# An attention matrix split over two PSUM banks and two engines, and a rearranged last tile

**Profile.** How to read it: one execution, slowest core, us unless ns; L and a number is a source line. 1 busy time by engine, 2 the same in 40 slices (tenths; PEclk the granted TensorE clock), 3 DMA queues, 4 the chain that set the end, 5 groups by cost and what they waited for, 6 DMA issues and landing times.

```text
span 476.2 us, 7468 instructions
## 1 busy us (share of the span) xinstructions
PE 455.2 (96%) x2334; PEld 373.0 (78%) x2334; DVE 340.1 (71%) x604; ACT 214.2 (45%) x415; POOL 278.9 (59%) x328
## 2 busy tenths in 40 slices
PE   4997999999999999999999999999999999999996
PEld 2765788878877678888878878888788888888884
DVE  5779888886799946655665888888778762755553
ACT  4763222222687744555542222222166652655552
POOL 2467544441799713887773344444368980678872
DMA  7701111100222410233442111110100000133333
GB/s 249 283 24 44 38 45 34 42 22 1 88 86 71 156 44 23 103 120 132 134 140 82 46 44 44 45 44 24 44 1 0 1 1 1 45 134 129 124 124 111
DMA packets 19400, 34.81 MB, mean 73 GB/s; under 512 B 2572, under 2 KB 2600, under 8 KB 19368
## 3 DMA queue, kind: packets, MB, share of 16 engines
q1 hardware_dynamic: 19352, 34.38, 21.6%
q10 hardware_dynamic: 16, 0.00, 0.0%
HBM read 25.99 MB, written 8.39 MB: 72 GB/s over the span
## 4 chain that ended last, share of the span: by engine, by line
PE 75%; DVE 11%; POOL 5%; ACT 4%; issue 3%; DVEq 1%; DMA 1%; ACTq 0%; POOLq 0%
PE PS L1088 20%; PE PS L1090 19%; PE PS L1089 19%; PE PS L1094 8%; PE PS L1306 6%; DVE zT_low L899 2%; PE PS L1259 2%; DVE z L698 1%; ACT z L659 1%; DVE ek_low L887 1%; DVE colbuf L895 1%; POOL rstd L355 1%; POOL eq L360 1%; DVE q_max L730 1%; POOL ek_low L430 1%
## 5 line engine op out<-in xcount | busy, mean ns | idle before, releaser
L659 ACT ACTIVATE z<-PS,filmB,filmA 128x128 f32<-128x128 f32 x128 | 48.1, 456 | 50.8 <-PE PS L1094 50.7
L365 POOL TENSOR_TENSOR exp_q<-exp_q,rq 128x512 f32<-128x512 f32 x26 | 27.3, 1050 | 67.7 <-DVE rq L738 67.7
L404 POOL TENSOR_TENSOR z_low<-z,z_high 128x512 fp32r<-128x512 f32 x32 | 45.6, 1431 | 27.4 <-ACT z_high L578 27.4
L1088 PE MATMUL PS<-Wo_high,ek_high 128*128 128x512 f32 x128 | 53.0, 414 | 1.5 <-POOL ek_low L430 0.8
L516 ACT ACTIVATE exp_q<-eq 128x512 f32<-128x512 f32 (+1 forms) x32 | 20.2, 631 | 71.8 <-PE PS L1094 49.3
L1006 DVE TENSOR_TENSOR z<-PS,z 128x512 f32<-128x512 f32 x32 | 22.1, 690 | 40.5 <-PE PS L1090 40.5
L1088 PE MATMUL PS<-ek_high,z_high 128*128 128x512 f32 x128 | 50.8, 397 | 0.0
L1088 PE MATMUL PS<-Wk_high,zT_high 128*128 128x512 f32 x120 | 50.5, 421 | 0.1
L1090 PE MATMUL PS<-Wo_high,ek_low 128*128 128x512 f32 x128 | 50.3, 393 | 0.0
L1089 PE MATMUL PS<-Wo_low,ek_high 128*128 128x512 f32 x128 | 50.0, 391 | 0.0
L1090 PE MATMUL PS<-ek_high,z_low 128*128 128x512 f32 x128 | 50.0, 390 | 0.0
(11 more groups left out here) (149 smaller groups left out, 1053.0 us busy)
## 6 DMA issues: line engine op xcount, KB each, us to landing
xs<-in_x SPq DMA_DIRECT2D x62, 256.0 KB, 2.5
out<-z SPq DMA_DIRECT2D x32, 256.0 KB, 2.0
z<-in_L_cond_film_emb_W SPq DMA_DIRECT2D x16, 256.0 KB, 2.5
k<-in_L_cond_Wk SPq DMA_DIRECT2D x4, 256.0 KB, 4.9
k<-in_L_cond_Wq SPq DMA_DIRECT2D x4, 256.0 KB, 6.4
eq<-in_L_cond_Wv SPq DMA_DIRECT2D x1, 1024.0 KB, 9.1
eq<-in_L_cond_film_out_W SPq DMA_DIRECT2D x1, 1024.0 KB, 9.3
z<-in_x SPq DMA_DIRECT2D x2, 256.0 KB, 2.7
```

The costliest lines, as they stand in the source:

```text
L365: g.tensor_tensor(heads(es[:, :]), heads(es[:, :]), per_head(rq[:, u, :]), ALU.mult).then_inc(en_ready, 1)
L404: g.tensor_tensor(z_l[:, i % RING, :], z32[:, i, :], z_h[:, i % RING, :].bitcast(F32), ALU.subtract).then_inc(zl_ready, 1)
L659: a.activation(s32[:, u, cols], PS[:, T_BANK[u], cols], ACT.Silu, bias=filmB[:, c, b:b + 1], scale=filmA[:, c, b:b + 1]).then_inc(silu_rea ...
L1088: nc.tensor.matmul(out_ps, lh, rh, start=start, stop=False)
```

**Timings so far.**

| | before |
|---|---|
| median of 3 runs | 477.24 us (477.06 to 478.32) |
| the profiled execution, its own time | 477.96 us |
| its span in the trace | 476.2 us |
| PE busy | 455.2 us (96%) |
| DVE busy | 340.1 us (71%) |
| POOL busy | 278.9 us (59%) |
| ACT busy | 214.2 us (45%) |
| share of PE in the chain that ended last | 75% |

**Reference program.**

```python
xn = _layernorm(x, norm_scale, norm_bias)
q = xn @ Wq + bq
k = xn @ Wk + bk
v = xn @ Wv + bv
mask = (src_mask == 1)[:, :, None]
k = jnp.where(mask, -jnp.inf, k)
v = jnp.where(mask, 0.0, v)
...
q = jax.nn.softmax(q, axis=-1)
k = jax.nn.softmax(k, axis=2)
attn = jnp.einsum('bhse,bhsd->bhed', k, v)
y = jnp.einsum('bhtd,bhed->bhte', q, attn)
...
emb_out = jax.nn.silu(emb) @ film_emb_W + film_emb_b
scale, shift = jnp.split(emb_out, 2, axis=-1)
h = _layernorm(y, film_norm_scale, film_norm_bias) * (1.0 + scale[:, None, :]) + shift[:, None, :]
h = jax.nn.silu(h) @ film_out_W + film_out_b
return x + h
```

**Change tried.** The product with Wv goes into two PSUM banks, half a matrix each (7 and 5), and each half is announced by itself. DVE multiplies both halves; the addition that finishes the first half runs on POOL, that of the second stays on DVE. The transposes of the film rows move from bank 5 to bank 2, and PE waits for their readers later. The low part of tile 1 (`s_low(1)`) moves from POOL to DVE, ahead of `y_out(3)`, and on POOL `rstd_y(3)` goes ahead of `residual(1)`. In the last batch the transposes of tile 15 stand inside the output product of tile 13, before its last quarter. The last result is added and stored as two halves of 256 columns, one issued by SP and one by ACT. Counts of semaphores are adapted.

```diff
+        def attn_at(half):
+            return PS[:, (7, 5)[half], half * D // 2:(half + 1) * D // 2]
         def y_at(i, u):
...
                         load_x(b + 1, 2 + i, i)
-                for i in range(TILES - 2, TILES):
-                    store(i, i % 2)
+                store(TILES - 2, 0)
+                if b + 1 < B:
+                    store(TILES - 1, 1)
+                else:
+                    sp.wait_ge(o_last, 1)
+                    sp.dma_start(out_t[b, TILES - 1][:, 0:D // 2], ob[:, 1, 0:D // 2]).then_inc(out_last, 16)
             for u in range(2):
-                sp.wait_ge(out_st[u], 16 * B * TILES // 2)
+                sp.wait_ge(out_st[u], 16 * (B * TILES // 2 - u))
+            sp.wait_ge(out_last, 32)
...
                 more = b + 1 < B
+                pool.wait_ge(rs_ready, 2 * b + 1)
+                g.tensor_tensor(R32[:, 0:C // 2, :], R32[:, 0:C // 2, :], cvm[:, 0:C // 2, :],
+                                ALU.add).then_inc(r_first, 1)
                 rstd_y(0, 0)
...
                 rstd_y(2, 0)
-                pipeline(pool, 0, TILES - 3, *P4_LOOP, [(1, s_low), (3, rstd_y), (1, residual)],
+                rstd_y(3, 1)
+                residual(1, 1)
+                pipeline(pool, 1, TILES - 3, *P4_LOOP, [(1, s_low), (3, rstd_y), (1, residual)],
                          {TILES - 4: more and (lambda: rstd_x(TILES, 2))})
...
                     if isinstance(i, int) and i < 2:
-                        need(act, sl_ready, b * (TILES - 1) - 1 + i)
-                    elif isinstance(i, int) and i == 2:
-                        act.wait_ge(sl_first, C * (b + 1))
+                        need(act, sl_ready, b * (TILES - 2) - 1 + i)
+                    elif isinstance(i, int) and i < 4:
+                        act.wait_ge(sl_first, (C + 1) * b + (C if i == 2 else C + 1))
                     else:
-                        act.wait_ge(sl_ready, b * (TILES - 1) + i - 2)
+                        act.wait_ge(sl_ready, b * (TILES - 2) + i - 3)
                     for c in range(C):
...
                           TILES - 1: b + 1 < B and (lambda: next_zT(1))})
+            act.wait_ge(o_last, 2)
+            act.dma_start(out_t[B - 1, TILES - 1][:, D // 2:D], ob[:, 1, D // 2:D]).then_inc(out_last, 16)
...
                     dve.wait_ge(ts_done, n0)
-                    dve.wait_ge(sl_ready, b * (TILES - 1))
+                    dve.wait_ge(sl_ready, b * (TILES - 2))
                     for slot in range(2):
...
-                dve.wait_ge(r_done, b + 1)
                 dve.wait_ge(rdm_ready, b + 1)
...
                     js = slice(half * C // 2, (half + 1) * C // 2)
-                    v.tensor_tensor(R32[:, js, :], PS[:, 7, half * D // 2:(half + 1) * D // 2]
-                                    .rearrange("p (c t) -> p c t", t=P), rdm[:, js, :], ALU.mult).then_inc(rs_ready, 1)
-                    dve.wait_ge(rs_ready, 2 * b + half + 1)
-                    v.tensor_tensor(R32[:, js, :], R32[:, js, :], cvm[:, js, :], ALU.add).then_inc(r_ready, 1)
+                    dve.wait_ge(r_done, 2 * b + half + 1)
+                    v.tensor_tensor(R32[:, js, :], attn_at(half).rearrange("p (c t) -> p c t", t=P), rdm[:, js, :],
+                                    ALU.mult).then_inc(rs_ready, 1)
+                dve.wait_ge(rs_ready, 2 * b + 2)
+                v.tensor_tensor(R32[:, C // 2:C, :], R32[:, C // 2:C, :], cvm[:, C // 2:C, :],
+                                ALU.add).then_inc(r_ready, 1)
...
                         dve.wait_ge(out_st[u], 8 * (n0 + i - u))
+                    if isinstance(i, int) and n0 + i == B * TILES - 1:
+                        for half in range(2):
+                            cols = slice(half * D // 2, (half + 1) * D // 2)
+                            v.tensor_tensor(ob[:, u, cols], PS[:, 5 + 2 * u, cols], xb[:, u, cols],
+                                            ALU.add).then_inc(o_last, 1)
+                        return
                     v.tensor_tensor(ob[:, u, :], PS[:, 5 + 2 * u, :], xb[:, u, :], ALU.add).then_inc(o_ready, 1)
...
                     dve.wait_ge(filmT, 1)
-                    fT = PS[:, 5, 0:2 * C * 2 * B].rearrange("p (c k b) -> p c k b", k=2, b=B)
+                    fT = PS[:, 2, 0:2 * C * 2 * B].rearrange("p (c k b) -> p c k b", k=2, b=B)
                     v.tensor_tensor(filmT_s[:, :, :], fT[:, :, 0, :],
...
                 y_norm(2, 0)
+                dve.wait_ge(sh_ready, b * (TILES - 1) + 1)
+                v.tensor_tensor(ek_l[:, 1, :], s32[:, 1, :], ek_h[:, 1, :].bitcast(F32),
+                                ALU.subtract).then_inc(sl_first, 1)
                 y_out(3, 1)
...
                         cols = slice(j * P, (j + 1) * P)
-                        last = nc.tensor.matmul(PS[:, 7, cols], Wv[:, c, cols], gT[:, c, cols], start=c == 0 and j == 0,
-                                                stop=c == C - 1, skip_group_check=True)
-                    if c == C - 1:
-                        last.then_inc(r_done, 1)
+                        last = nc.tensor.matmul(attn_at(j // 2)[:, j % 2 * P:(j % 2 + 1) * P], Wv[:, c, cols],
+                                                gT[:, c, cols], start=c == 0 and j % 2 == 0, stop=c == C - 1,
+                                                skip_group_check=True)
+                        if c == C - 1 and j % 2 == 1:
+                            last.then_inc(r_done, 1)
...
                     for j in range(C):
-                        if i == 0 and j % 2 == 0:
-                            pe.wait_ge(r_ready, 2 * b + j // 2 + 1)
+                        if i == 0 and j == 0:
+                            pe.wait_ge(r_first, b + 1)
+                        if i == 0 and j == 2:
+                            pe.wait_ge(r_ready, b + 1)
                         last = nc.tensor.matmul(y[:, j, :], eq[:, i, j * P:(j + 1) * P], R32[:, j, :],
...
                 def project_out(i, u):
-                    if i:
-                        pe.wait_ge(sl_ready, b * (TILES - 1) + i)
+                    if i > 1:
+                        pe.wait_ge(sl_ready, b * (TILES - 2) + i - 1)
+                    if i == 1:
+                        pe.wait_ge(sl_first, (C + 1) * (b + 1))
                     if b == 0 and i == 0:
                         pe.wait_ge(wo_low, C)
-                        pe.wait_ge(film_out, 2)
                     need(pe, o_ready, n0 + i - 1)
...
                         if i == 0:
-                            pe.wait_ge(sl_first, C * b + c + 1)
+                            pe.wait_ge(sl_first, (C + 1) * b + c + 1)
                         cols = slice(c * P, (c + 1) * P)
...
                                      Wl["o"][:, c, :], c == 0, c == C - 1)
+                        if b + 1 == B and i == TILES - 3 and c == 2:
+                            transpose_y(TILES - 1, 1)
                     last.then_inc(o_done, 1)
...
                     for c in range(2 * C):
-                        last = nc.tensor.transpose(PS[:, 5, c * 2 * B:(c + 1) * 2 * B],
+                        last = nc.tensor.transpose(PS[:, 2, c * 2 * B:(c + 1) * 2 * B],
                                                    film[:, c // C, (c % C) * P:(c % C + 1) * P],
...
                 attend(1, 1)
+                if b == 0:
+                    pe.wait_ge(film_out, 2)
                 transpose_e(TILES - 1, 1, 2)
...
                     project_k(TILES, 0)
-                transpose_y(TILES - 1, 1)
+                    transpose_y(TILES - 1, 1)
                 project_out(TILES - 2, 0)
```

More of the change, by code:

```diff
@@ L139, in cond_block @@
         wv_scaled, wo_low, cvm_s = sem("wv_scaled"), sem("wo_low"), sem("cvm_s")
-        out_st = [sem("out_st_0"), sem("out_st_1")]
+        out_st, out_last = [sem("out_st_0"), sem("out_st_1")], sem("out_st_last_tile")
         consts, pow_s, ident_s, head_s = sem("consts"), sem("pow_s"), sem("ident_s"), sem("head_s")
@@ L159, in cond_block @@
                              "gt_ready", "r_done", "r_scaled", "r_ready"))
+        r_first, o_last = sem("r_ready_first_half"), sem("o_ready_last_tile")
         msb_s, sh_first, sl_first = sem("k_max_rows_s"), sem("s_high_first_tile"), sem("s_low_first_tile")
@@ L1055, in s_low_last @@
                     dve.wait_ge(sh_ready, b * (TILES - 1) + i)
-                    dve.wait_ge(sl_ready, b * (TILES - 1) + i - 1)
+                    dve.wait_ge(sl_ready, b * (TILES - 2) + i - 2)
                     v.tensor_tensor(ek_l[:, u, :], s32[:, u, :], ek_h[:, u, :].bitcast(F32),
```

**Effect.** Change in run time: -0.42%.

| | before | after |
|---|---|---|
| median of 8 runs | 477.52 us (476.96 to 478.73) | 475.51 us (475.14 to 476.3) |
| ratio after / before | | 0.9958 (0.9949 to 0.9968) |
| the profiled execution, its own time | 477.96 us | 475.6 us |
| its span in the trace | 476.2 us | 473.8 us |

What follows compares the result with a forecast made beforehand. PE, busy 96% of the span, was taken as the bound, so only its few gaps could be closed. Terms of 1.1, 0.4, 0.6 and 0.1 us sum to 2.2; less 0.2 held back, 477.24 becomes 475.2 us, range 474.3 to 476.6.

Steps and rivals of the forecast that it cites:

- the attention matrix: Where it is made, once per batch: the first attend product ends about 0.55 us earlier, 1.1 us for both batches.
- the low part of tile 1: PE's 0.41 us wait for it: DVE subtracts in 0.8 us instead of 1.27; after delays, 0.4 us in all.
- the end: Last transposes come 0.69 us earlier, so the last low part is ready earlier and PE's last product starts 0.6 us sooner.
- the last result in halves: At the final addition and store: halved additions cost some 0.1 us, two half-size stores may give back 0.2: 0.1 us.
- reserve of 0.2 us for new waits: Held back from the summed saving of 2.2 us for new waits between DVE and POOL.
- other side: Moved work delays tile 3's transposes and tile 2's low part, small stores end later: 478.9 us; slower by over 0.3%: 0.03.

**Why the prediction was right in its total and not in its terms.**

The measured 475.51 us lies 0.3 us above the predicted 475.2 us and inside the range of 474.3 to 476.6 us, and the kernel became faster, as forecast. The forecast saving was 2.0 us and the medians give 2.0 us; the 0.3 us is the median of the kernel before, 477.52 us in its eight runs instead of the 477.24 us that was the starting point. The two traced executions saved 2.52 us in four stretches: 0.79 us from late in the first batch's second stage to the second batch, 0.76 us from the second batch's last first-stage tile to the last statistics of its third stage, 0.79 us from there to the last addition, and 0.18 us from there to the end. The terms were off in opposite directions: the attention matrix was forecast some 0.4 us too high, the low part of tile 1 some 0.6 us too low, the end 0.3 us too low, and 0.2 us was held back. That the total came out so near is in part luck.

**The main cause** of the saving is less idle time of PE: 18.4 us of the span instead of 21.0, with its busy time the same (455.2 and 455.4 us). Half of what went, 1.3 us, stood ahead of its output products (1.5 us before, 0.2 us after). The largest piece is the wait for the low part of tile 1, once in each batch. DVE writes that part in 0.69 us where POOL took 1.27 us, and the output product of tile 1 now follows that of tile 0 after 3.23 us instead of 3.86. With the low part of tile 1 back on POOL, in POOL's old order, and all else changed, the kernel took 476.48 us instead of 475.51, and the stretches of the two batches were 0.50 and 0.48 us longer: 0.98 us of the 2.52. Second comes the end, 0.79 us in the traced executions, third the attention matrix, with 0.68 us for both batches, and last the last result in halves, 0.18 us. (The sizes depend on what else is there: the two batches gained 1.55 us, and 0.98 and 0.68 make 1.66. Without the other part, tile 1 is worth 0.87 us and the attention matrix 0.57 us.)

**The attention matrix (predicted 1.1 us, measured 0.68 us).** The prediction said that each first attend product would end 0.55 us earlier; it began 0.06 us later than before, counted from the product with Wv, and took 0.29 us less, so that the statistics behind it began 0.23 us earlier. That PE would no longer stop between the halves was right. The failed step is PE's start, forecast some 0.26 us earlier, as POOL's addition ends. Three things made it later. DVE's first multiplication began 0.34 us sooner than before, not the forecast 0.43. POOL's addition was put at half of its 1.27 us for 512 columns and took 0.72. And PE began 0.14 us after POOL's end. DVE's addition, which ran beside POOL's and took 0.77 us instead of 0.43, cost nothing here: it ended at 403.90 us, and PE, which had begun at 403.76, did not wait for it. With two banks but both additions on DVE, each took 0.42 or 0.43 us, PE began 0.40 us sooner than in the changed kernel but stopped between the halves again, the statistics began 0.12 us sooner, and the kernel took 475.63 us, the same within the spread of the runs. With POOL's addition but one bank it took 476.57 us. So the whole gain of this part comes from the two banks with their separate announcements: DVE may begin on the first half while PE still writes the second. The first statistics account for 0.46 us of the 0.68; the rest comes up in the products behind them, and no run isolates it.

**The low part of tile 1 (predicted 0.4 us, measured 0.98 us).** The mechanism was right and the size was not. The step that failed is the delay that was set against the gain: the later statistics of tile 3 and POOL's later low part of tile 2 were to leave 0.2 us per batch. The prediction also put DVE's subtraction at 0.8 us, and it took 0.69. Of the 0.63 us won at tile 1, tile 2 gave back 0.13 us (4.25 us to the next product instead of 4.12), so some 0.5 us stayed.

**The end (predicted 0.6 us, measured 0.79 us in the traced executions).** The size was near, the reason given was not the one that matters. The prediction moved the last transposes 0.69 us forward, so that the last low part would be ready 0.6 us sooner. The low part did come that much sooner on its chain: DVE's last subtraction began 7.77 us after DVE's last statistics, against 8.46. But PE waited for it in the kernel before (0.48 us) because two instructions met, DVE's subtraction that writes the low part and POOL's addition of the output bias to the input rows (the residual). The subtraction began at 468.55 us there and took 1.39 us; this row of POOL is from the same stretch of its timeline:

```profile
468.10 1.29 POOL L438 TENSOR_TENSOR z<-xs,bo_rows 128x512 f32<-128x512 f32 x1 [2.22 <-DMA xs<-in_x]
```

POOL adds the residual until 469.39 us. The subtraction, which reads two operands from SBUF, ends at 469.94, 0.55 us after it: 1.39 us instead of 0.69. With the transposes back in their old place, but the residual held until the subtraction had run, the subtraction took 0.69 us, the stretch up to the last addition was 12.21 us (12.17 in the changed kernel, 12.96 before), and the kernel took 475.53 us. With the transposes back and nothing else, the two started within 0.01 us of each other, the subtraction took 1.82 us, and this stretch was 1.20 us longer than in the changed kernel. So moving the transposes works because it takes the subtraction out of the residual's way. How often the two meet is open: over ten executions of that last kernel the median was 475.96 us, 0.45 us above the changed kernel, with a ratio to the kernel before (0.9959) that does not differ from that of the changed one (0.9958). The 0.79 us are therefore shown for the traced executions only.

The Trainium skill, SBUF — State Buffer, section "Who interferes with whom", says that a DVE instruction with two SBUF inputs contends with a GpSimd instruction that reads SBUF, since the second input comes through a read interface that both share, and its summary adds that the second to issue fully blocks until the first finishes. The traces agree, to 0.15 us: the one that came second ended 0.14 or 0.15 us sooner than its own length behind the end of the first. DVE's subtraction (0.69 us alone) ended 0.54 or 0.55 us after POOL's addition. In the one run where DVE came first, by 0.12 us, its subtraction took 0.69 us, and POOL's addition took 1.72 us instead of 1.29 and ended 1.15 us after it.

**The reserve of 0.2 us for new waits** was not needed: the one new overlap of the two engines, at the attention matrix, made DVE's addition longer, but PE did not wait for it.

**The last result in halves (predicted 0.1 us, measured 0.18 us).** From the start of the addition to the issue of the last store there pass 0.79 us instead of 0.72, and from that issue to the end 2.22 us instead of 2.47. So the halved additions cost 0.07 us and the smaller stores gave back 0.25 us, against some 0.1 and 0.2 us in the forecast.

**The other side** (478.9 us, if the work moved between DVE and POOL delayed the transposes of tile 3 and the low part of tile 2 by over a microsecond) did not come: the product of tile 2 lost 0.13 us.

What stays open: whether the new order on POOL is needed beside the move of the low part to DVE, as the two were never run apart; whether each half announced by itself would do in a single bank; and how often the collision at the end happens in the kernel before.

**What to carry to other kernels.**

When a wait on a busy TensorE is to be closed, price the instruction that ends it in the company it will have. A GpSimd and a VectorE instruction that both read SBUF and overlapped here cost about what they would cost one after the other, and at the end, separating the two in time brought as much as rearranging TensorE's work (12.21 and 12.17 us). Handing one of two additions to GpSimd brought nothing, because TensorE waited first for the one on GpSimd, which took 0.72 us instead of 0.42. What did help was to give the two halves of a PSUM result a bank and an announcement each, since the reader had waited for the whole of it. And short parts of a large kernel are better compared by stretches of the trace, which repeated to some hundredths of a us here where nothing had changed, than by medians of executions that spread over 1 us; but one trace shows one execution, and a collision that depends on a DMA's landing needs the spread of the runs beside it.

**What the runs showed of the hardware.**

- DVE's subtraction of 512 columns with both inputs in SBUF took 0.69 us alone and 1.39 or 1.82 us when POOL had begun an addition 0.45 or 0.01 us ahead of it. It ended 0.54 or 0.55 us behind POOL's; for an addition of 256 columns (0.43 us alone), 0.28 us behind. That is 0.14 or 0.15 us less than its length alone.
- When DVE was 0.12 us ahead, POOL's addition took 1.72 us instead of 1.29.
- POOL's addition of 256 columns took 0.72 us, more than half of the 1.27 to 1.29 us for 512 columns; DVE's took 0.43 and 0.69 us.
- A wait cost more than PE's idle time in its row: ahead of the last output product of the kernel before it was 0.48 us, and the stretch around it was 0.75 us shorter where only the collision was taken away and 0.79 us shorter where the transposes came early.
